# Moving loads, small products and stores in a two-layer attention and expert kernel

## What was changed

Six things are moved or added. (1) The second group's contexts are loaded whole once the old batch's values are computed; the load of sw3 goes from the third to the fourth step of that loop, and the fill of idle rows with zeros goes behind the second group. (2) Nine products of a tile of ones with itself come first on TensorE, and the small bias products go ahead of the first transposes. (3) The gathered expert rows have three buffers in place of two. (4) ScalarE requests the next group's queries at the end of turns 4 and 8. (5) On VectorE the finish of a batch comes before statistics and further maxima; on GpSimd the parts of the maxima are made at other places. (6) In the tail one projection of the third group moves behind the last output projection, and the last group's results are stored from ScalarE's queue.

```diff
--- before.py
+++ after.py
@@ -37,6 +37,7 @@
 NV = 10
 EPS = 1e-5
 NEG = -1e9
+WARMING = 9
 TWO_MINUS_ONES = -1.0 - 0xBF80 / 2.0 ** 23
 
 
@@ -194,16 +195,10 @@
         def load_inputs(i):
             sp.dma_start(x_res[:, i * G:(i + 1) * G, :], dram["x"][i * G:(i + 1) * G].rearrange("b s d -> s b d")).then_inc(s[f"x_in{i}"], 16)
 
-        def load_context_T(i, j):
+        def load_context(i, j):
             b = i * G + j
             sp.dma_start(ctxT[:, j, :, :], dram["ctx_t"][b].rearrange("(c p) k -> p c k", p=P)).then_inc(s[f"ctx_in{j}"], 16)
 
-        def load_context(i, j):
-            load_context_T(i, j)
-            load_context_rows(i, j)
-
-        def load_context_rows(i, j):
-            b = i * G + j
             for rows in (slice(0, S), slice(S, KC)):
                 sp.dma_start(ctxn[rows, j, :, :], dram["ctx"][b].rearrange("(c p) d -> p c d", p=KC)[rows]).then_inc(s[f"ctx_in{j}"], 16)
 
@@ -243,19 +238,16 @@
         sp.dma_start(sb3_b[:], dram["sb3"].rearrange("(o e) n -> o e n", o=1).to_broadcast([S, SE, D])).then_inc(s["small_in"], 16)
         for j in range(G):
             sp.wait_ge(s["u_ps"], j + 1)
-            load_context_rows(1, j)
             sp.wait_ge(s["v_ps"], j + 1)
-            load_context_T(1, j)
+            load_context(1, j)
             keyed(j)
             if j < 3:
                 load_keyed(G + j)
-                dst, name = ((sw1, "sw1"), (sw2, "sw2"), (sw3, "sw3"))[j]
+            if j != 2:
+                dst, name = ((sw1, "sw1"), (sw2, "sw2"), None, (sw3, "sw3"))[j]
                 sp.dma_start(dst[:], dram[name].rearrange("e (c p) n -> p e c n", p=P)).then_inc(s["shared_in"], 16)
         for dst, name in ((before, "before"), (iota, "iota"), (lower, "lower"), (steps, "steps"), (tiles, "tiles"), (region, "region"), (partition, "partition")):
             sp.dma_start(dst[:], dram[name]).then_inc(s["route_in"], 16)
-        sp.wait_ge(s["zeros_ready"], 1)
-        sp.dma_start(dram["xg"][E * REGION:ROWS, :].rearrange("(t p) d -> p t d", p=P),
-                     zeros[:].unsqueeze(1).to_broadcast([P, E, D])).then_inc(s["idle_rows"], 16)
         load_inputs(2)
         load_inputs(3)
         for i in range(1, NG - 1):
@@ -264,7 +256,10 @@
                 load_context(i + 1, j)
             for j in range(G):
                 keyed(i * G + j)
-
+            if i == 1:
+                sp.wait_ge(s["zeros_ready"], 1)
+                sp.dma_start(dram["xg"][E * REGION:ROWS, :].rearrange("(t p) d -> p t d", p=P),
+                             zeros[:].unsqueeze(1).to_broadcast([P, E, D])).then_inc(s["idle_rows"], 16)
 
         sp.wait_ge(s["o_ps"], B)
         sp.wait_ge(s["o_read"], B)
@@ -1141,25 +1136,29 @@
             mm(bank[6][0:S, 0:GE], before[:], row, start=True, stop=True)
             mm(bank[6][:, GE:2 * GE], ones[0:S, :], row, start=True, stop=True).then_inc(s["pos_ps"], 1)
 
+        t.wait_ge(s["ones_ready"], 1)
+        for k in range(WARMING):
+            mm(bank[7][:, 0:P], ones[:], ones[:], start=True, stop=True)
+
         t.wait_ge(s["qk_in"], 16 * 2)
         for c in range(C):
             for k in range(C):
                 last = mm(bank[c][:, 0:D], wq_t[:, k, c * P:(c + 1) * P], wk_t[:, k, :], start=k == 0, stop=k == C - 1)
         last.then_inc(s["fold_ps"], 1)
+        t.wait_ge(s["bias_in"], 32)
+        for c in range(C):
+            for k in range(C):
+                mm(bank[5][:, GS + c:GS + c + 1], wk_t[:, k, c * P:(c + 1) * P], cols[:, 0, k:k + 1], start=k == 0, stop=k == C - 1)
         t.wait_ge(s["vo_in"], 16 * 2)
         for c in range(C):
             for k in range(C):
                 last = mm(bank[2 + c][:, 0:D], wv_t[:, k, c * P:(c + 1) * P], wo[:, k, :], start=k == 0, stop=k == C - 1)
         last.then_inc(s["fold_ps"], 1)
-        t.wait_ge(s["ident_in"], 16)
-        inputs_over(0)
-        t.wait_ge(s["bias_in"], 32)
-        for c in range(C):
-            for k in range(C):
-                mm(bank[5][:, GS + c:GS + c + 1], wk_t[:, k, c * P:(c + 1) * P], cols[:, 0, k:k + 1], start=k == 0, stop=k == C - 1)
         t.wait_ge(s["rep_ready"], 2 * C)
         for k in range(C):
             mm(bank[5][0:S, GS + C:GS + C + 1], rep[:, 0, k, :], cols[:, 0, k:k + 1], start=k == 0, stop=k == C - 1)
+        t.wait_ge(s["ident_in"], 16)
+        inputs_over(0)
         for k in range(C):
             last = mm(bank[5][0:S, 0:D], rep[:, 0, k, :], wq_t[:, k, :], start=k == 0, stop=k == C - 1)
         last.then_inc(s["fold_ps"], 1)
@@ -1303,7 +1302,7 @@
     rw1, rw2, rw3 = weights
     h1, h2, rows, rowsT, rb12, rb3, y, w12 = tensors
     s = {n: sem("c_" + n) for n in (
-        "rows_in0", "rows_in1", "rT_ps", "rT_ready", "p1_ps", "p2_ps", "h1_ready", "silu_ready", "h2_ready",
+        "rows_in0", "rows_in1", "rows_in2", "rT_ps", "rT_ready", "p1_ps", "p2_ps", "h1_ready", "silu_ready", "h2_ready",
         "glu_ready", "y_ps", "y_ready", "bias_in0", "bias_in1", "w1_ready", "w2_ready")}
     s.update({n: sem("c_" + n) for n in ("rb3_in0", "rb3_in1")})
     s.update({n: pool_semaphore("c_" + n) for n in ("y_out0", "y_out1")})
@@ -1327,9 +1326,9 @@
         for n in range(NTILE):
             q = n % 2
             at = sp.value_load(row_base[0:1, n:n + 1], min_val=0, max_val=ROWS - P)
-            if n >= 2:
-                sp.wait_ge(s["rT_ps"], n - 1)
-            sp.dma_start(rows[:, q, :], xg[bass.ds(at, P), :]).then_inc(s[f"rows_in{q}"], 16)
+            if n >= 3:
+                sp.wait_ge(s["rT_ps"], n - 2)
+            sp.dma_start(rows[:, n % 3, :], xg[bass.ds(at, P), :]).then_inc(s[f"rows_in{n % 3}"], 16)
             e = sp.value_load(expert_row[0:1, n:n + 1], min_val=0, max_val=E - 1)
             if n >= 2:
                 sp.wait_ge(s["h2_ready"], n - 1)
@@ -1427,8 +1426,8 @@
             beside(a, n + 1)
 
     def rows_T(t, n):
-        q = n % 2
-        t.wait_ge(s[f"rows_in{q}"], (n // 2 + 1) * 16)
+        q = n % 3
+        t.wait_ge(s[f"rows_in{q}"], (n // 3 + 1) * 16)
         if n:
             t.wait_ge(s["rT_ready"], n)
         for c in range(C):
@@ -1580,6 +1579,11 @@
 
 
 
+    def results_out(eng, i):
+        for j in range(G):
+            eng.wait_ge(s["res_ready"], i * G + (j + 1))
+            eng.dma_start(out[i * G + j], x_res[:, i * G + j, :]).then_inc(s["res_out"], 16)
+
     def load_key_copies(eng, b, a):
         eng.dma_start(kst[b % 4][a:DEPTH:3, :, :].rearrange("p h t -> p (h t)"),
                       kscr[b].rearrange("s (d g) x -> d s (g x)", d=HD)[:, 0:3:2 if a == 2 else 1, :][:, 0:2, :]).then_inc(s[f"k_in{b % 4}"], 16)
@@ -1646,11 +1650,6 @@
             for k in range(3):
                 sp.dma_start(qst[i % 2][DEPTH + k:DEPTH + k + 1, :, j * S:(j + 1) * S], mT[k * NH:(k + 1) * NH, b % 2, :]).then_inc(s[f"mrow_in{b % 2}"], 16)
 
-        def results(i):
-            for j in range(G):
-                sp.wait_ge(s["res_ready"], i * G + (j + 1))
-                sp.dma_start(out[i * G + j], x_res[:, i * G + j, :]).then_inc(s["res_out"], 16)
-
 
         sp.wait_ge(routed["w2_ready"], NTILE)
         load_keys(sp, 1)
@@ -1667,13 +1666,13 @@
             if b + 1 < B:
                 maxima(b + 1)
             what, i = blocks_in(b)
-            if what == "f":
-                results(i)
+            if what == "f" and i < NG - 2:
+                results_out(sp, i)
             if b + 4 < B:
 
                 sp.wait_ge(s["st_ps"], (b + 1) * 4 * NKC)
                 load_keys(sp, b + 4)
-        results(NG - 1)
+        results_out(sp, NG - 2)
         sp.wait_ge(s["res_out"], 16 * B)
 
     def add_bias(pool, i):
@@ -1748,16 +1747,19 @@
             parted(pool, j // 2 + 4)
         rstd_of(pool, n, NORMS["q", i])
         normalized_beside(pool, i, NORMS["q", i])
-        parted(pool, 6)
-        parted(pool, 7)
+        for b in (6, 7):
+            parted(pool, b)
         split_queries(pool, i)
         split_rest(pool, i)
-        for i, batches in enumerate(((8,), (9, 10, 11, 12), (13, 14, 15))):
-            for b in batches:
-                parted(pool, b)
+        parted(pool, 8)
+        for i, batches in enumerate(((9, 10, 11, 12), (13, 14, 15), ())):
             rstd_of(pool, n, NORMS["f", i])
             normalized_beside(pool, i, NORMS["f", i])
+            for b in batches[:1]:
+                parted(pool, b)
             add_bias(pool, i)
+            for b in batches[1:]:
+                parted(pool, b)
         i = NG - 1
         rstd_of(pool, n, NORMS["f", i], AHEAD)
         rstd_of(pool, n, NORMS["f", i] + 1, LAST)
@@ -1890,14 +1892,16 @@
                 maximum(b + 2, 0)
                 maximum(b + 2, 1)
             turned(b + 1)
+            if b:
+                finish(b - 1)
+            if ahead_of:
+                maximum(b + 2, 2)
             if kind == "q":
                 v.wait_ge(s["added"], 2 * G)
                 mean_var(v, n, k)
-            if b:
-                finish(b - 1)
             if ahead_of:
```

(15 more changed lines are left out.)

## The computation

```python
x = x + layernorm0(softmax(mask(q @ k.T / 16)) @ v @ Wo + bo)    # q from layernorm(x); k, v from the context
h = layernorm(x)
p, e = top_2(softmax(h @ gate_w + gate_b))                       # 2 of 8 experts for each row
x = x + mean(swiglu(h, shared_0), swiglu(h, shared_1)) + sum(p * swiglu(h, expert_e))
x = x + attention_16_heads(layernorm(x), ctx_1024) @ Wo.T        # head size 16
x = x + layernorm(x) @ W.T + b + (layernorm(x) @ V_r) @ C.T
```

## Where the time went without the edit

| what | value |
|---|---|
| time, median of 3 runs | 755.6 us (753.85 to 757.37) |
| the profiled execution's own time | 755.58 us |
| its span | 753.7 us |
| TensorE matmuls busy | 728.7 us, 97% |
| VectorE busy | 463.3 us, 61% |
| ScalarE busy | 312.1 us, 41% |
| GpSimd busy | 271.4 us, 36% |
| DMA | 113.87 MB, mean 151 GB/s |
| chain that ended last: TensorE | 82% |
| chain that ended last: DMA, SyncE queue | 5%, 3% |

### Profiler output for the unedited kernel

One profiled execution on the slowest core, in us unless ns is written; L12 is line 12 of the kernel. 1 busy time (PEld: TensorE's weight loads), 2 busy tenths in 40 slices (PEclk: granted clock), 3 DMA queues, 4 the chain that ended last, 5 costly groups with the idle time before them and its releaser, 6 DMA issues.

```text
span 753.7 us, 15549 instructions
## 1 busy us (share of the span) xinstructions
PE 728.7 (97%) x5784; PEld 562.2 (75%) x5784; DVE 463.3 (61%) x1052; ACT 312.1 (41%) x556; POOL 271.4 (36%) x320
## 2 busy tenths in 40 slices
PE   6998999999999999999999999999999989999996
PEld 4685667766766666599999998989777767677774
DVE  4677673557546577734444564838678867688625
ACT  1223221431133131235555555455247755565571
POOL 4985334252230443602210414223744425305051
PEclk9999999999999999999999999999999999999999
DMA  9799933533341295913343423353887756754001
GB/s 247 200 301 301 242 105 120 170 92 82 123 125 52 90 381 194 303 45 83 116 135 107 122 65 95 119 151 118 246 236 215 190 146 174 205 139 127 27 2 50
DMA packets 73068, 113.87 MB, mean 151 GB/s; under 512 B 14929, under 2 KB 59346, under 8 KB 71074
## 3 DMA queue, kind: packets, MB, share of 16 engines
q1 hardware_dynamic: 60928, 80.17, 37.2%
q10 hardware_dynamic: 5906, 17.03, 8.0%
q0 software_dynamic: 6160, 15.67, 6.5%
HBM read 84.27 MB, written 28.41 MB: 149 GB/s over the span
## 4 chain that ended last, share of the span: by engine, by line
PE 82%; DMA 5%; DVE 4%; SPq 3%; POOL 2%; issue 1%; ACT 1%; ACTq 0%; DVEq 0%; POOLq 0%
PE ps L1452 16%; PE ps L1087 12%; PE ps L1461 7%; PE ps L1102 7%; PE ps L2176 5%; PE ps L2205 5%; PE ps L2196 4%; PE ps L1121 4%; PE ps L2169 2%; PE ps L1133 2%; PE ps L1057 2%; PE ps L1029 2%; PE ps L2150 2%; DMA qst<-mT 2%; PE ps L2105 2%; SPq L208 2%
## 5 line engine op out<-in xcount | busy, mean ns | idle before, releaser
L1825 DVE TENSOR_REDUCE mxh<-ps 112x2 f32<-112x750 f32 x128 | 115.9, 932 | 31.4 <-PE ps L2176 28.6
L1452 PE MATMUL ps<-rowsT,w 128*128 128x128 f32 x1120 | 130.8, 275 | 0.0
L1452 PEld LDWEIGHTS ps<-rowsT,w 128*128 128x128 f32 x1120 | 128.0, 192 | 0.1
L2025 ACT ACTIVATE d_pT<-ps 125x448 f32<-125x448 f32 x192 | 92.9, 548 | 61.5 <-PE ps L2196 57.6
L1087 PE MATMUL ps<-x1T,sw 128*128 128x448 f32 x256 | 101.3, 540 | 0.0
L1406 ACT ACTIVATE w<-rw 128x1024 f32 x70 | 73.8, 1056 | 59.5 <-PE ps L1452 57.0
L1087 PEld LDWEIGHTS ps<-x1T,sw 128*128 128x128 f32 x256 | 47.6, 190 | 38.8 <-issue 35.9
L1345 POOL DMA_DIRECT2D yscr<-y x35 | 19.8, 565 | 155.3 <-DVE y L1379 155.3
L1461 PE MATMUL ps<-rw,h 128*128 x280 | 66.4, 380 | 0.0
L2176 PE MATMUL ps<-kst,qst 96*112 96x375 bf16 x256 | 63.6, 335 | 1.9 <-ACT d_xhT L1944 0.9
L897 ACT ACTIVATE silu<-ps,sb 128x448 f32<-128x448 f32 x32 | 20.3, 634 | 96.9 <-PE ps L1087 96.8
(11 more groups left out here) (257 smaller groups left out, 1192.8 us busy)
## 6 DMA issues: line engine op xcount, KB each, us to landing
kst<-kscr SPq DMA_DIRECT2D x39, 378.0 KB, 5.6
rw<-in_rw SPq DMA_DIRECT2D x24, 512.0 KB, 9.4
kscr<-ka SPq DMA_DIRECT2D x16, 567.0 KB, 4.1
cT<-in_ctx_t SPq DMA_DIRECT2D x17, 378.0 KB, 4.6
ctxT<-in_ctx_t SPq DMA_DIRECT2D x16, 378.0 KB
ctxn<-in_ctx SPq DMA_DIRECT2D x16, 336.0 KB
qst<-qscr ACTq DMA_DIRECT2D x12, 448.0 KB, 6.8
rows<-xg SPq DMA_DIRECT2D x35, 128.0 KB, 2.8
```

The costliest lines, as they stand in the source:

```text
L1452: last = mm(bank[1 + 2 * q + k][:, block], w12[:, k, c, block], rowsT[:, q, c * P:(c + 1) * P], start=c == 0, stop=c == C - 1)
L1825: V.tensor_reduce(mxh[:, b % 2, 2 * g:2 * g + 2], ps[0:S, p:p + 2, 0:K], axis=AX_X, op=ALU.max).then_inc(s["s_max"], 1)
L2025: A(pT[:, q % 2, k, :], bank[4 + k][0:KC, 0:QUAD * S], ACT.Exp).then_inc(s["p_ready"], 1)
```

## On the chip

Run time went up by 0.78%.

The changed kernel took 760.86 us (median of 12 runs, 758.18 to 762.22) against 755.61 us (750.67 to 757.37) for the kernel before, taken beside it. The ratio is 1.0078 with a 95% interval of 1.0058 to 1.0099: slower by 0.8%. The profiled span went from 753.7 to 759.2 us.

A forecast was written before the change was run, and what follows sets the result against it. TensorE, busy 97% of the span, was taken to bound the kernel. Sum: 755.6 + 1.0 - 1.2 - 1.5 - 0.5 - 0.5 = 752.9 us, range 748.5 to 757.5 us.

The forecast's parts named there:

- the term for the queries: Turns 4 and 8: requesting queries at the turn's end, away from the small rows of maxima, removes at most 2.6 us, counted 1.5.
- The start: First products on TensorE: nine products of ones and small products ahead of the transposes gain 1.2 us, not kept past 77 us.
- The shared weight sw3: Before the first up product: the later-issued weight lands at 78.5 us, the wait grows to about 3 us, the stretch loses 1 us.
- the worst case: Third shared weight lands at 83 us, TensorE waits over 7 us, returns at a lower clock; the kernel takes 759.5 us.
- The expert rows: Gathered expert rows: three slots instead of two remove at most 1.7 us of waiting, counted 1.2 us.
- The finish on VectorE: End of a batch on VectorE: the earlier finish gives about 0.5 us.
- The tail: End of the kernel: result stores issued on two queues give about 0.5 us, since the last addition is not earlier.

## Looking back

### Why the prediction was wrong

The forecast was 752.9 us in a range of 748.5 to 757.5 us; the kernel took 760.9 us, 5.3 us more than the 755.6 us before.

**The main cause of the measured outcome is the query request of turn 8, moved to the turn's end.** There it runs beside the key load that TensorE needs one short turn later. The keys landed 12.9 us after their last issue instead of 5.6, TensorE stood still for 5.2 us, and then ran at a mean granted clock of 0.66 for 10 us. Between the projection of turn 8 and the last transposed scores the kernel lost 8.1 us against the one before: 5.2 us of waiting and 2.9 us for the rest, mainly slow products (the delay against the kernel before grew by 2.4 us in the 5 us behind the wait; the first score, transposed-score and value groups behind the wait took 0.87, 0.93 and 1.32 us where the usual ones take 0.53, 0.56 and 0.77). With this one request put back the whole change took 753.3 us; this request moved alone in the kernel before made 759.5 us of 754.4; and with the request left late but cut by 840 KB the kernel took 754.0 us, beside 754.3 us of the kernel before. "DMA: Bandwidth & Descriptors" of the Trainium skill, section "Queues, rings and completion order", says that the SyncE and ScalarE queues have rings on the same 16 DMA engines, which take turns between them. By that page a second queue brings no second bandwidth, and the trace agrees: in the two windows with both loads the DMA engines moved 277 and 253 GB/s with their share at 1.07 and 1.03, and in the window with the key load but no queries, before, 256 GB/s at 0.94.

**The step that failed** is the term for the queries: the prediction said that requesting them at the turn's end, away from the small rows of maxima, removes up to 2.6 us and counted 1.5 us of gain. It asked only what the request would stop disturbing, not what it would now meet. What it would meet was in the trace before: the DMA engines were 0.94 busy with the keys from 660 to 665 us and only 0.36 busy just ahead, and the queries fitted because they came 11 us earlier. 1,344 KB of queries at some 265 GB/s are 5.2 us by estimate, added to a key load that had one turn of 8 us to land. Where 1.5 us of gain were counted, putting the request of turn 8 back made the kernel 6.3 to 7.6 us faster.

What it would stop disturbing was read too high as well. The 2.6 us are two waits, and the trace of the kernel before has them here:

```profile
608.52 0.57 PE L2196 MATMUL ps<-qst,kst 128*128 128x112 bf16 x8 [1.87 <-DMA qst<-mT]
...
645.51 0.57 PE L2196 MATMUL ps<-qst,kst 128*128 128x112 bf16 x8 [0.73 <-DMA qst<-mT]
```

The second ended 3.3 us before the queries of turn 8 were requested, at 648.8 us, so their move could win nothing there; the wait is 0.9 us in the kernel after. The first lies in turn 4 and went with that turn's request moved; with it put back too, the wait was 1.7 us again. But 1.2 us of waiting on GpSimd's parts of the maxima came up in its place, and the turn became only 0.6 us shorter (11.6 us instead of 12.2).

**The start** was foretold as 1.2 us and was 1.2 us: the first query product began at 14.15 us instead of 15.32. Behind the nine products of ones the first eight fold products took 2.12 us instead of 3.78. That the gain is lost again by 77 us was also said; TensorE did come 4.1 us early to the scores just ahead, and the wait on the third shared weight took most of that.

**The shared weight sw3** was foretold to land at 78.5 us and hold TensorE for 3 us. It was issued at 66.2 us and landed by 76.0 us, 9.8 us later instead of the 15.0 us of the loads before, and held TensorE for 2.8 us: the load came 2.5 us earlier than assumed, and TensorE, free at 73.2 us, 2.4 us earlier. That the wait fits is luck: two misses cancel. The stretch with the start was put at 1.0 us slower and was 0.6 us slower at the second stage. What was not priced as a likely case is the clock: 0.79 in the 8 us behind the wait, four small products in 1.91 us instead of the usual 1.03. It had been named only in the worst case, whose 759.5 us lie near the 760.9 us measured by another way: there the weight lands at 83 us and TensorE waits over 7 us for it. With sw3 early again and all else kept TensorE went on at the same 76.0 us, and the second stage began 1.8 us earlier. Over all traces, though, it began at 112.8 to 116.2 us with sw3 late and at 112.8 and 113.8 us with sw3 early, so what the late sw3 costs is not settled.

**The expert rows**: counted 1.2 us. The wait fell from 1.7 to 0.2 us, and the start in the kernel after less the start before went from +0.6 to -1.2 us between the shared experts and the first values behind the tiles, 1.8 us. Right in kind, a little small; no run had this part alone.

**The finish on VectorE**: counted 0.5 us. The wait of 0.8 us on the heads is gone, but the same turn (4) now waits 1.0 us on a maximum (VectorE). With the queries of turn 4 requested in the middle as before, this turn takes 12.2 us with either order. Not a gain: a wait turned into another.

**The tail**: counted 0.5 us. From the end of the last addition to the end of the span it took 5.6 us before (748.06 to 753.7) and 4.8 us after (754.40 to 759.2), so the stores on two queues probably brought 0.8 us; no run had them alone. But the projection moved behind the last output projection no longer covers the last normalization: TensorE waits 0.6 us there on VectorE, and the last additions began 6.3 us later than before while the last transposed scores were 5.5 us later, which is 0.8 us lost. The tail as a whole is worth nothing in this trace.

With the queries of turn 8 and the third shared weight both back at their old places, the rest of the change gave 751.6 us, a ratio of 0.9958 (0.9924 to 0.9991) to the kernel before. So the rest is worth about 2.7 us (0.7 to 5.7), which part of it brings how much is not shown, and the sign of the whole was set by the queries of turn 8.

### What to carry to other kernels

Before a large load is moved away from what it disturbs, see first that the wait really comes after its request. Then list every transfer that is due in the stretch it moves to, with its bytes and the time by which it is needed, and divide by the GB/s that the full windows show: a queue of another engine does not help when both draw on the same DMA engines. Here the load requested 11 us ahead of the keys held nothing up; the same load requested 1.1 us ahead of them cost 6.3 to 7.6 us. A semaphore that counts several loads makes the last of them the one that matters, whichever is used first. And a wait of some microseconds on TensorE is to be priced with the slow products behind it.

### What the runs showed of the hardware

The cost of a wait is not its length. Behind the 5.2 us wait the mean clock was 0.66 for 10 us, behind the 2.8 us wait on sw3 0.79 for 8 us, but with that weight and turn 8's request both back at their old places, behind a wait of 2.9 us on a context, at nearly the same time, it was 1.00 from 64 to 84 us. In the kernel before, waits of only 1.0 and 1.5 us in the same stretch went with a clock of 0.86:

```profile
64.00:76.00 12.00, 9.48 (x45) 6.35 (x45) 6.40 (x19) 4.22 (x11) 8.78 (x8) 0.86 1.08 313
```

All four traces with the third shared weight loaded late have a lowered clock between 64 and 84 us (0.79 to 0.93 in a window), behind waits on it of 2.3 to 3.8 us. The two changed kernels with it loaded early have 1.00 throughout, with waits on a context of 3.3 and 2.9 us. But in the kernel before with only turn 8's request moved, a wait of 2.5 us on a context was followed by four score products in 2.84 us instead of 1.51, and the clock was 0.86.

"TensorE: Matmul & The Clock Gate" of the Trainium skill, in "What's actually happening", says that the clock goes by "how busy the PE has been recently", with a low level of 1.2 GHz. By that page slow products can follow a stretch in which TensorE did little, and the traces agree in that the low level came behind waits, though not behind each of them. Why one wait of this length is followed by it and another is not stays open.

The first eight fold products take 2.12 us behind 18 other matmul instructions (the nine products of ones) and took 3.78 us from rest. The granted clock is 1.00 over the first 15 us of both traces, so the column does not show this difference; the durations do.
